# The routed attention of four samples as one row of 32 head pairs, with the projections cut into units between them

### Which function is being tuned?

```python
x = x + slot_attention(cond, ctx, layernorm(x))      # 4 samples x 1024 tokens x 512, 3 rounds
# then, with x_in = layernorm(x), a routed transformer layer on the 256 best tokens of each sample:
scores = x_in @ w_router
_, idx = top_k(scores, 256)
x_sel = take_along_axis(x_in, idx[:, :, None], axis=1)
h = rmsnorm(x_sel, g1)
q, k, v = moveaxis((h @ W_qkv.T).reshape(4, 256, 3, 16, 32), 2, 0)
att = einsum('bqhd,bkhd->bhqk', q, k) / sqrt(32)
att = softmax(where(triu(ones((256, 256)), 1), -inf, att))
o = einsum('bhqk,bkhd->bqhd', att, v).reshape(4, 256, 512)
x_attn = o @ W_out.T
h2 = rmsnorm(x_sel + x_attn, g2)
x_ff = silu(h2 @ W1.T) * (h2 @ W2.T) @ W3.T          # hidden width 1365
out = x + x_in.at[idx].set(x_sel + x_attn + x_ff)
```

### What does the change do?

The 32 head pairs of the four samples become one unrolled row. The projections of the neighbouring samples are cut into units: T and N transpose a tile of normalised rows, Q makes 128 query or key columns, V a tile of values, O a tile of the output projection. These stand between the steps of the pairs and take turns on three PSUM banks (5 to 7). The fourth sample's pairs have only the output projection and second transposes of the third, and the first feed-forward chunk, between them. The scores of every pair now go to banks 0 and 1, the transposes to 2 and 3, the values to 4. On ScalarE the copy of pair n now stands ahead of the exponentials of pair n + 2. The weights for queries and keys are scaled and split, and the first sample's rows are gathered, normalised and transposed, within the last slot round. The sums of squares for the first normalisation are no longer made on VectorE; GpSimd works the row scale out of the variance. The last sample's final tiles, its scores and its token ranking are spread over the first two samples' pairs. The feed-forward network is one unrolled sequence of 22 chunks with no break between the halves, and its first chunks are loaded and split during the fourth sample's pairs. Many buffers move to other places in SBUF.

The diff, cut to its core:

```diff
+    wqk = [at("wqk_h", [P, C, 2 * D], 64 * KB, f32r), at("wqk_l", [P, C, 2 * D], 32 * KB, f32r)]
+    wv = [at("wv_h", [P, C, D], 0, f32r), at("wv_l", [P, C, D], 48 * KB, f32r)]
+    wo = [at("wo_h", [P, C, D], 8 * KB, f32r), at("wo_l", [P, C, D], 56 * KB, f32r)]
+    qk = at("qk", [P, 2, 8, CAP], 16 * KB)
+    yy0 = at("yy0", [P, QT, D], 80 * KB)
+    hn = at("hn", [P, QT, D], 84 * KB)
+    hT = [at("hTh", [P, C, CAP], 88 * KB, f32r), at("hTl", [P, C, CAP], 92 * KB, f32r)]
+    stg_l = at("stg_l", [P, NT, D], 96 * KB)
+    yyr = at("yyr", [P, (B - 1) * QT, D], 112 * KB)
+    prb = at("prb", [P, 3, 2, 3 * P], 128 * KB)
+    pT = at("pT", [P, 2, 2, 3 * P], 137 * KB)
+    oT = [at("oTh", [P, C, CAP], 144 * KB, f32r), at("oTl", [P, C, CAP], 148 * KB, f32r)]
...
+    PAIRS = B * HP
...
+    CHUNKS = 2 * FC
+    UNITS = ([("T", 0, 0), ("T", 0, 1)] + [("Q", 0, u) for u in range(8)] + [("V", 0, 0), ("V", 0, 1)]
+             + [("T", 1, 0), ("T", 1, 1)] + [("Q", 1, u) for u in range(8)] + [("V", 1, 0), ("V", 1, 1)]
+             + [("T", 2, 0), ("T", 2, 1), ("O", 0, 0), ("O", 0, 1)] + [("Q", 2, u) for u in range(4)]
+             + [("N", 0, 0), ("Q", 2, 4), ("N", 0, 1)] + [("Q", 2, u) for u in range(5, 8)] + [("V", 2, 0), ("V", 2, 1)]
+             + [("O", 1, 0), ("O", 1, 1), ("T", 3, 0), ("T", 3, 1), ("Q", 3, 0), ("N", 1, 0), ("N", 1, 1)]
+             + [("Q", 3, u) for u in range(1, 8)] + [("V", 3, 0), ("V", 3, 1)]
+             + [("O", 2, 0), ("O", 2, 1), ("N", 2, 0), ("N", 2, 1)])
+    UNIT_BANK = {x: 5 + (k + 1 if k < 2 else k - 1) % 3 for k, x in enumerate(UNITS)}
+    UNIT_BANK.update({("O", B - 1, 0): 2, ("O", B - 1, 1): 3, ("N", B - 1, 0): 7, ("N", B - 1, 1): 4})
...
-        with sp.Fori(0, 2) as h:
-            for ch in range(FC):
-                r = ch % RING
-                before = RING + h * FC + (ch - RING if ch >= RING else last_in_place(r) - FC)
-                sp.wait_ge(sem("fw_split"), 3 * (before + 1))
-                sp.nop(nofuse=True)
-                sp.dma_start(wst1[:, r, :, :], a["w1T"][:, cut(ch)].rearrange("(c p) n -> p c n", p=P))\
-                    .then_inc(sem(f"fw_in{r}"), 16)
...
-                sp.dma_start(wst3[:, r, :], a["w3T"][cut(ch), :]).then_inc(sem(f"fw_in{r}"), 16)
-    def routed_pe(pe):
+        sp.wait_ge(sem("vq_done"), B * QT)
+        for m in range(CHUNKS):
+            ch, r = m % FC, m % RING
+            if m >= RING:
...
+        def bank_free(x):
+            if unit_before(x):
+                pe.wait_ge(sem(unit_read(unit_before(x))[0]), unit_read(unit_before(x))[1])
+        def T(q, t):
+            bank_free(("T", q, t))
+            pe.wait_ge(sem("hn_ready"), q * QT + t + 1)
+            tr(hn[:, t, :], bank(UNIT_BANK["T", q, t])).then_inc(sem("tr_h"), 1)
+        def Q(q, u):
+            bank_free(("Q", q, u))
+            if u == 0:
+                pe.wait_ge(sem("h_split"), q * QT + QT)
+                pe.wait_ge(sem("w_split"), 2 + C)
+            if q == 0 and u == 2:
+                pe.wait_ge(sem("down_read"), AHEAD + ALL_TILES - 2)
+            for c in range(C):
+                last = mm3(pe, bank(UNIT_BANK["Q", q, u])[:, 0:CAP], pair(wqk, ALL, c, cut(u)), pair(hT, ALL, c, ALL),
+                           c == 0, c == C - 1)
+            last.then_inc(sem("qk_done"), 1)
...
+    def routed_pe(pe, T, Q, V, O, N):
+        def scores(n):
+            q, i = divmod(n, HP)
             if i == 0:
                 pe.wait_ge(sem("qk_read"), q * 8 + 8)
-            if i >= 2:
-                pe.wait_ge(sem("masked_ready"), q * HP + i - 1)
-            for h in (2 * i, 2 * i + 1):
+            if n >= 1:
+                pe.wait_ge(sem("masked_ready"), n)
+            else:
+                pe.wait_ge(sem("down_read"), AHEAD + ALL_TILES)
+            for g in range(2):
+                h = 2 * i + g
                 r, e = 32 * (h % 4), h // 4
                 rows_ = slice(r, r + HD)
-                out = bank(h % 4)
-                nc.tensor.matmul(out[:, 0:P], qk[rows_, e, 0:P], qk[rows_, 4 + e, 0:P], start=True, stop=True)
-                last = nc.tensor.matmul(out[:, P:3 * P], qk[rows_, e, P:CAP], qk[rows_, 4 + e, :],
+                nc.tensor.matmul(bank(g)[:, 0:P], qk[rows_, q % 2, e, 0:P], qk[rows_, q % 2, 4 + e, 0:P],
+                                 start=True, stop=True)
+                last = nc.tensor.matmul(bank(g)[:, P:3 * P], qk[rows_, q % 2, e, P:CAP], qk[rows_, q % 2, 4 + e, :],
                                         start=True, stop=True)
             last.then_inc(sem("att_done"), 1)
...
+        def values(n):
+            q, i = divmod(n, HP)
+            pe.wait_ge(sem("pT_ready"), n + 1)
+            if i == 0:
+                pe.wait_ge(sem("vq_read"), q * QT + QT)
+            if n >= 2 and n % 2 == 0:
+                pe.wait_ge(sem("o_split"), n // 2)
+            for g in range(2):
+                h = 2 * i + g
+                r = 32 * (h % 4)
                 cs = cut(h, HD)
-                p_ = pT[:, i % 2, h % 2, :]
-                out = bank(6 + e // 2)[r:r + HD, :]
-                o = e % 2 * CAP
-                nc.tensor.matmul(out[:, o:o + CAP], vt[:, 0, cs], p_[:, 0:CAP], start=True, stop=False)
-                last = nc.tensor.matmul(out[:, o + P:o + CAP], vt[:, 1, cs], p_[:, CAP:], start=False, stop=True)
+                p_ = pT[:, n % 2, g, :]
+                out = bank(4)[r:r + HD, :]
+                nc.tensor.matmul(out[:, 0:CAP], vt[q % 2][:, 0, cs], p_[:, 0:CAP], start=True, stop=False)
+                last = nc.tensor.matmul(out[:, P:CAP], vt[q % 2][:, 1, cs], p_[:, CAP:], start=False, stop=True)
             last.then_inc(sem("o_done"), 1)
-        def attend(q):
-            for i in range(HP):
-                if i + 2 < HP:
-                    scores(q, i + 2)
...
+                    pe.wait_ge(sem("y_ready"), TL + t - 1)
+                last = mm3(pe, bank(t), pair(guT, ALL, m % 2, cut(t)), pair(u3, ALL, m % RING, ALL),
+                           ch == 0, ch == FC - 1)
+            last.then_inc(sem("ff_done"), 1)
+        for u in range(8):
+            Q(0, u)
+        V(0, 0)
+        scores(0)
+        V(0, 1)
+        scores(1)
+        for n in range(PAIRS):
+            q, i = divmod(n, HP)
+            if q < 2 and i == 6:
+                V(q + 1, 0)
+            if q == 2 and i == 6:
+                Q(3, 4); Q(3, 5); Q(3, 6); Q(3, 7)
+            if n + 2 < PAIRS:
+                scores(n + 2)
+            if q == 0:
+                if i == 1:
+                    T(1, 0)
+                if 2 <= i < 6:
+                    Q(1, 2 * i - 4)
+                if i == 7:
+                    V(1, 1)
+            if q == 1:
+                if i == 0:
+                    T(2, 0)
+                if i in (2, 3):
+                    Q(2, 2 * i - 4)
+                if i == 4:
+                    N(0, 0)
+                if i == 5:
+                    Q(2, 5)
+                if i == 7:
+                    V(2, 1)
...
+                T(1, 1)
+            if q == 1:
+                if i == 4:
+                    Q(2, 4)
+                if i == 5:
+                    Q(2, 6)
+            if q == 2:
+                if i == 3:
+                    T(3, 1)
+                if i == 4:
+                    N(1, 0)
+                if i == 5:
+                    Q(3, 2)
+            if n >= 1:
...
+                Q(1, 2 * i - 3)
+            if q == 1:
+                if i == 0:
+                    T(2, 1)
+                if i in (2, 3):
+                    Q(2, 2 * i - 3)
+                if i == 4:
+                    N(0, 1)
+                if i == 5:
+                    Q(2, 7)
+            if q >= 1 and i == 1:
+                O(q - 1, 1)
+            if q == 2:
+                if i == 4:
+                    N(1, 1)
+                if i == 5:
+                    Q(3, 3)
+            if q == 3 and i == 4:
+                N(2, 1)
+        values(PAIRS - 1)
+        up(1, 0)
+        pe.wait_ge(sem("o_split"), B * EB)
+        up(1, 1)
+        O(3, 0); O(3, 1)
+        down(0)
+        up(2, 0); up(2, 1)
+        N(3, 0); N(3, 1)
+        down(1)
+        pe.wait_ge(sem("hf_ready"), B * QT)
+        for m in range(3, CHUNKS):
+            if m == FC:
+                pe.wait_ge(sem("h2_split"), B * QT)
+            up(m, 0); up(m, 1)
+            down(m - 1)
...
+    def routed_act_early(act, normalize):
+        A = nc.scalar
+        def queries_hi():
+            act.wait_ge(sem("qw_in"), 3 * 16)
+            act.wait_ge(sem("upd_done"), ALL_TILES)
+            for c in range(C):
+                A.activation(wqk[0][:, c, :], wqk_st[:, c, :], ACT.Copy, scale=g1c[:, c:c + 1])\
+                    .then_inc(sem("w_hi"), 1)
...
+        def keep(n):
+            act.wait_ge(sem("turned"), n + 1)
+            if n >= 2:
+                act.wait_ge(sem("o_done"), n - 1)
```

(214 more changed lines are left out.)

904 lines of the change are left out of this document (483 added, 421 removed).

### What did one profiled run look like?

The page is one execution under the profiler, slowest core; times in us unless marked ns, Lnnn a source line. Parts: engine busy times, 40 slices in busy tenths (PEclk is TensorE's granted clock), DMA queues, the critical chain, the costliest instruction groups (busy, mean ns, idle before and its releaser), DMA issues.

```text
span 2630.8 us, 31285 instructions
## 1 busy us (share of the span) xinstructions
PE 2379.8 (90%) x11492; PEld 1926.3 (73%) x11492; DVE 1614.4 (61%) x2942; ACT 979.8 (37%) x1637; POOL 1059.4 (40%) x1520
## 2 busy tenths in 40 slices
PE   6988799999989999998999999899999556886997
PEld 3777688888878888877888887788888445654876
DVE  5777565657565675766576677657576665334532
ACT  1555433343334333333334333343334144445332
POOL 0555316161553536254443526363443573223100
PEclk9999899999999999999999999999999868777999
DMA  3576000000230000124000012400000222001330
GB/s 119 206 268 244 29 1 0 1 1 33 96 144 13 9 17 5 53 96 152 5 21 5 9 49 96 152 5 21 5 17 9 104 81 65 1 0 53 101 111 16
DMA packets 87247, 158.49 MB, mean 60 GB/s; under 512 B 12217, under 2 KB 34745, under 8 KB 84030
## 3 DMA queue, kind: packets, MB, share of 16 engines
q1 hardware_dynamic: 82710, 150.26, 16.4%
q0 software_dynamic: 2944, 6.31, 0.8%
q10 hardware_dynamic: 1450, 0.04, 0.0%
HBM read 106.21 MB, written 50.38 MB: 60 GB/s over the span
## 4 chain that ended last, share of the span: by engine, by line
PE 54%; DVE 20%; POOL 10%; issue 5%; ACT 5%; DMA 4%; SPq 0%; ACTq 0%; DVEq 0%; POOLq 0%
PE ps L204 17%; PE ps L206 16%; PE ps L205 16%; DVE moments L1399 4%; DMA ctx<-in_ctx_dram 2%; POOL gT1l L1933 2%; DVE mx L1698 2%; PE ps L970 2%; ACT prob L1315 2%; DVE zTl L1467 1%; DVE prob L1650 1%; DVE slots L1749 1%; DVE tbuf L1736 1%; POOL prb L708 1%; PE ps L964 1%
## 5 line engine op out<-in xcount | busy, mean ns | idle before, releaser
L204 PE MATMUL ps<-zTh,kTl 128*128 128x512 f32 (+1 forms) x912 | 336.3, 369 | 26.5 <-ACT prob L1315 22.5
L206 PE MATMUL ps<-zTh,kTh 128*128 128x512 f32 (+1 forms) x912 | 327.4, 359 | 0.0
L205 PE MATMUL ps<-zTl,kTh 128*128 128x512 f32 (+1 forms) x912 | 327.3, 359 | 0.0
L204 PE MATMUL ps<-vh,prob_lo 128*128 128x512 f32 x768 | 307.4, 400 | 11.5 <-DVE prob_lo L1680 11.5
L206 PE MATMUL ps<-vh,prob_hi 128*128 128x512 f32 x768 | 300.1, 391 | 0.0
L205 PE MATMUL ps<-vl,prob_hi 128*128 128x512 f32 x768 | 299.4, 390 | 0.0
L1467 DVE TENSOR_TENSOR zTl<-ps,zTh 128x512 fp32r<-128x512 f32 x224 | 151.1, 683 | 230.4 <-ACT zTh L1198 230.4
L1835 POOL TENSOR_SCALAR rs_m<-mv_m 128x1 f32<-128x1 f32 x96 | 39.4, 411 | 608.0 <-DVE mv_m L1401 606.0
L204 PEld LDWEIGHTS ps<-zTh,kTl 128*128 128x128 f32 x912 | 174.0, 191 | 60.7 <-ACT prob L1315 26.2
L1315 ACT ACTIVATE prob<-ps,nb 128x1024 f32<-128x1024 f32 x96 | 107.3, 1118 | 295.9 <-DVE nb L1703 295.9
L1180 ACT ACTIVATE zbuf<-slots,rs_m 128x512 f32<-128x512 f32 x96 | 78.4, 816 | 344.3 <-POOL rs_m L1839 344.3
(11 more groups left out here) (298 smaller groups left out, 5794.7 us busy)
## 6 DMA issues: line engine op xcount, KB each, us to landing
ctx<-in_ctx_dram SPq DMA_DIRECT2D x8, 1024.0 KB, 11.4
slots<-in_x_dram SPq DMA_DIRECT2D x8, 1024.0 KB, 11.6
stg<-in_x_dram SPq DMA_DIRECT2D x8, 1024.0 KB, 10.1
x_d<-stg SPq DMA_DIRECT2D x8, 1024.0 KB, 6.2
kT_d<-kTh SPq DMA_DIRECT2D x6, 1024.0 KB, 4.7
kT_d<-kTl SPq DMA_DIRECT2D x6, 1024.0 KB, 6.7
s_d<-slots SPq DMA_DIRECT2D x6, 1024.0 KB, 4.4
v_d<-vh SPq DMA_DIRECT2D x6, 1024.0 KB, 6.4
```

What stands on the lines that cost most here:

```text
L204: nc.tensor.matmul(out, ll, rh, start=start, stop=False)
L205: nc.tensor.matmul(out, lh, rl, start=False, stop=False)
L206: return nc.tensor.matmul(out, lh, rh, start=False, stop=stop)
```

### What were the times without the change?

| | before |
|---|---|
| time, median of 3 (lowest to highest) | 2639.43 us (2638.29 to 2642.58) |
| time of the profiled execution | 2632.51 us |
| its span | 2630.8 us |
| PE busy | 2379.8 us, 90% |
| DVE busy | 1614.4 us, 61% |
| POOL busy | 1059.4 us, 40% |
| ACT busy | 979.8 us, 37% |
| mean granted TensorE clock | 0.95 of full speed |

### Faster or slower?

Faster: a run takes 3.4% less time than it did.

| | before | after |
|---|---|---|
| time, median | 2638.86 us | 2549.07 us (2547.81 to 2549.85) |
| ratio to before, 95% interval | | 0.9657 (0.9641 to 0.9672) |
| span of the profiled execution | 2630.8 us | 2547.0 us |
| mean granted TensorE clock | 0.950 | 0.968 |

The kernel is 3.4% faster: 90 us by the medians, 83.8 us by the two spans. The two differ because the profiled execution before (2632.5 us) lies 6 us under its median, while the one after (2548.7 us) lies at its median.

A forecast was written before the change was run, and what follows sets the result against it. Slot rounds stay bound by TensorE; behind them no engine is full. First exponentials at 2107 plus 208 give 2315; plus 185, 13 and some 4, a span near 2517 us, scaled to 2526 us, range 2500 to 2565.

The forecast's parts named there:

- The mechanism: From the slot rounds' end to the feed-forward: exponentials start earlier and projections fill the pairs' waits; this stretch took 268 us before.
- The first exponentials come at 2107 us: Behind the slot rounds' end near 2085 us: exponentials start at 2107 instead of 2157.6 us, with less work ahead of them.
- 208 us from the first exponentials to the last values: Row of 32 pairs: matmuls, waits and some low clock take 208 us, so the last values come near 2315 us.
- 182 us of matmuls at full clock: TensorE in the row: 32 pairs at about 3.2 us are 102 us; three projections and small units add 80.
- 26 us for waits and low clock: Rest of the row's 208 us: waits and some low clock left, above all in the fourth sample.
- 185 us of products, 13 us of tail and 4 us of waits behind the row: Behind the last values: feed-forward and last output projection 185 us, tail from the last addition 13, waits on gathers some 4.
- 9 us between the span and the timed runs: Whole kernel: timed runs lie 9 us above the span, so a span near 2517 us becomes 2526 us.
- The strongest way to the other side: In the pairs: units waiting for PSUM banks or copies stall TensorE, 10.3 us a pair, ending near 2645 us; slower 0.03.

### Why was the prediction right in sign and range, and 23 us short?

**The main cause of the gain is the row of pairs that never drains and has the projections between its steps.** With the projections of queries, keys and values put back into one block for each sample, and the row drained at each sample's end, and everything else left as changed, the kernel took 2603.4 us instead of 2549.1: 54 of the 90 us. With the block alone it took 2568.3 us. So, undone in this order, 35 us is the row that no longer drains, and 19 us the units that fill the pairs' waits (22 by the ratios to the kernel before, and 23 by the row itself); no run drained the row with the units left spread. Both act in two ways, as the windows of the row show. TensorE idles less (65 us of the row in the drained kernel, 43 with the block, 32 in the kernel after), and its granted clock rises with it (0.77, 0.83, 0.91), so the same 1162 matmuls take 195, 183 and 171 us. The two levels of the clock show in single rows: from one 512-column product to the next it is 0.42 to 0.43 us at 1.2 GHz and 0.23 us at 2.4 GHz (timeline of TensorE after).

```profile
2342.68 0.63 PE L212 MATMUL ps<-h2Tl,u1h 128*128 128x512 f32 x1
2343.10 0.63 PE L213 MATMUL ps<-h2Th,u1h 128*128 128x512 f32 x1
...
2345.41 0.39 PE L213 MATMUL ps<-h2Th,u1h 128*128 128x512 f32 x1
2345.64 0.39 PE L211 MATMUL ps<-h2Th,u1l 128*128 128x512 f32 x1
```

The Trainium skill, page "TensorE: Matmul & The Clock Gate", section "HAM oscillation — how this bites in real kernels", describes a kernel whose products come in bursts, with waits for transfers between them, and start each burst at the lower clock. Here the waits are for other engines; the three windows agree, with less clock where there is more waiting.

**The rest is the earlier start and the unbroken feed-forward, less what the fourth sample lost.** No run put the old start or the old feed-forward back alone, so this part is read from traces. In the drained kernel, which is 30.3 us shorter than the kernel before by their spans, the first copy of a pair comes 31.5 us earlier and the stretch behind the last copy is 18.1 us shorter; its row is 19.3 us longer, all of it in the fourth sample (48.3 us instead of 25.0), while the other three take 4 us less. In the kernel after, the first copy comes 26.9 us earlier, the row is 38.8 us shorter, and the stretch behind the last copy is again 18.1 us shorter. Nearly all of that last part is how soon feed-forward products follow: after 3.7 us (2338.4 to 2342.1) instead of 21.6 us (2404.1 to 2425.7). From there to the first of the last additions it is 191.8 us against 192.5. TensorE's two waits for split weights, 11.9 us in all, are gone, but the fourth sample's output projection and a new wait of 6.3 us now stand inside.

The fourth sample's pairs grew from 25.0 to 47.5 us. Moving the feed-forward's preparation out of them gave 10.6 us back there and lost 9.5 us behind them, at an unchanged time (2545.3 us, ratio 0.9654 against 0.9657). So about half of that growth is the preparation; the rest was not taken apart (the output projection and second transposes of the third sample now stand there too). ScalarE's exponentials put ahead of its copy again, as before the change, made no clear difference (2552.9 us, ratio 0.968, with overlapping intervals).

Step by step, with the sum as the prediction had it:

- *The mechanism.* The prediction gave two sources, the earlier start and projections that fill the pairs' waits. Both are there, but the larger share of what the runs could undo, 35 us against some 20, hangs on the three drains between the samples, which its working did not name.

- *The first exponentials come at 2107 us.* This is the step that failed. They came at 2130.8 us, 24 us later. The forecast moved work into the last slot round and took that round's end, about 2085 us, as fixed, and the exponentials as 22 us behind it. The last slots were written at 2102.8 us instead of 2083.6, and the exponentials came 28.0 us behind that. Timelines of VectorE, before and after, the last write of the eleventh round and that of the twelfth:

```profile
1941.67 0.74 DVE L1749 SCALAR_TENSOR_TENSOR slots<-tbuf,rs_p,bp_row 128x512 f32<-128x512 f32 x1
...
2083.60 0.75 DVE L1749 SCALAR_TENSOR_TENSOR slots<-tbuf,rs_p,bp_row 128x512 f32<-128x512 f32 x1 [0.53 <-POOL rs_p L1837]
```

```profile
1950.69 0.74 DVE L2118 SCALAR_TENSOR_TENSOR slots<-tbuf,rs_p,bp_row 128x512 f32<-128x512 f32 x1
...
2102.80 0.75 DVE L2118 SCALAR_TENSOR_TENSOR slots<-tbuf,rs_p,bp_row 128x512 f32<-128x512 f32 x1 [0.53 <-POOL rs_p L2212]
```

- *What the 19 us are.* The last round, which took the new work in, grew from 141.9 to 152.1 us, 10.2 us more; in six variants that all have this work in it, it took 151.5 to 153.7 us. The other 9.0 us were there at the end of the eleventh round, and the change puts no computation before that point. The profiled executions of those variants reached that point anywhere from 1943.1 to 1949.8 us, so much of it is how one execution differs from another. How much, if any, the change costs there stays open: there is one trace of the kernel before, of an execution 6 us under its median.

- *What lengthened the last round and its exit.* In the last round GpSimd was busy for 69.0 us instead of 52.4, and TensorE for 140.8 instead of 133.5. TensorE stood 6.2 us for one gelu remainder from GpSimd, whose queue had gathers and row scales ahead of it. Behind the round it stood 11.5 us for a copy of the first query units, which ScalarE held behind a normalisation that waited for GpSimd (timeline of TensorE after):

```profile
2080.89 0.76 PE L211 MATMUL ps<-w2h,gT1l 128*128 128x512 f32 x1 [6.22 <-POOL gT1l L2310]
...
2115.53 0.58 PE L211 MATMUL ps<-hTh,wqk_l 128*128 128x256 f32 x1 [11.48 <-ACT qk L599]
```

- *No single wait was the bound.* With the copies freed from that normalisation and the final tiles ahead of the scatter, the first exponentials came 23.4 instead of 28.0 us behind the last slots. But GpSimd's first multiplication, the next step of the same pair, came 33.4 instead of 30.1 us behind them, and the time did not fall (2553.6 us). In the kernel after GpSimd was waiting when the reciprocal came, for 5.6 us. In this variant GpSimd was late, after waits of 6.0 us for a variance and 4.0 us for a gather's indices, because the scatter that writes them had moved right ahead of the gather. With the gelu remainders also ahead of the row scales inside the round it was 2552.1 us. So the start is a chain through several engines, and each new order traded one wait for another. Whether an order without these waits, or less work on GpSimd, would bring the first pair sooner stays open: no run tried either.

- *208 us from the first exponentials to the last values.* It took 211.3 us (2130.8 to 2342.1). The sum held, but by luck, as its parts did not. It had 182 us of matmuls at full clock and 26 us for waits and low clock. In the trace TensorE is busy for 175.7 us at a mean clock of 0.90, by our estimate 158 us of work at full clock and 18 us for the low clock, and it idles for 36 us. The work was too high because a pair was put at 3.2 us: the 40 us that this was read from have 18 us at full clock in them, and eight copies and not six or seven, so 2.3 us a pair. The forecast also read the spacing of the pairs before as 7.3 us from two entries of the chain, which skipped a pair between them. The copies of the fourth sample show 25.0 us for seven spacings, 3.6 us each. The loop of a pair was thus half as long as thought. The row cost much before because it drained and because of the low clock, and less because of slow pairs. The fourth sample, which the forecast took as a lighter one, is hardly shorter than the others.

- *185 us of products, 13 us of tail and 4 us of waits behind the row, 202 in all.* It took 204.9 us, of which the tail was 13.1. That size was right.

- *9 us between the span and the timed runs.* Each execution takes 1.7 us longer than its own span, in the kernel before (2632.5 against 2630.8) as after (2548.7 against 2547.0). The rest of the 9 us was that the profiled execution of the kernel before was faster than its median. Carrying it over put 7 us too much into the forecast and hid part of the miss: by spans it was 2517 against 2547, 30 us. Those are 24 us at the first exponentials, 3 in the row and 3 behind it.

- *The strongest way to the other side*, units that stall TensorE inside every pair until a pair takes 10.3 us, did not come. A pair takes 6.5 us on average (201.8 us over 31 spacings).

### What carries over to other kernels?

When several engines take turns on short pieces, look at the places where the row of pieces drains before you look at one piece: with the same work between them, 35 us hung on three drains and some 20 us on spreading the units. Work that is moved ahead into a busy stage lengthens that stage (here the last round, by 10 us), so its end is not a fixed point of a forecast. An earlier first instruction is worth nothing until the whole loop of the first piece can run, and putting a queue in another order can trade one wait for another: a gather right behind the scatter that it reads from cost GpSimd 4.0 us. Before two traces are compared at a late time, align them at a point that the edit does not touch: the same unchanged slot rounds ended up to 8 us apart in these executions.

### What did the runs show of the hardware that was not expected?

A one-column operation of GpSimd takes more than twice as long while VectorE reads two large operands from SBUF. The rows below are GpSimd's power operations in the last round (timeline of GpSimd after), and the two remainders of the query weights on VectorE that overlap the last two:

```profile
2064.25 0.57 POOL L2212 TENSOR_TENSOR rs_p<-rs_p,minus_half 128x1 f32<-128x1 f32 x1
...
2072.52 1.55 POOL L2212 TENSOR_TENSOR rs_g<-rs_g,minus_half 128x1 f32<-128x1 f32 x1
...
2076.71 1.40 POOL L2212 TENSOR_TENSOR rs_p<-rs_p,minus_half 128x1 f32<-128x1 f32 x1
```

```profile
2072.38 1.25 DVE L796 SCALAR_TENSOR_TENSOR wqk_l<-wqk_st,g1c,wqk_h 128x1024 fp32r<-128x1024 f32 x1
...
2076.42 1.25 DVE L796 SCALAR_TENSOR_TENSOR wqk_l<-wqk_st,g1c,wqk_h 128x1024 fp32r<-128x1024 f32 x1
```

In these rows the operation takes 0.57 us by itself and 1.55 and 1.40 us beside the 1.25 us remainders; it ends only after they do. The Trainium skill, page "SBUF — State Buffer", section "Who interferes with whom", states that a VectorE instruction with two SBUF inputs and a GpSimd instruction that reads SBUF exclude each other, and that the later one waits until the other is done; the trace agrees. The weights' remainders, put into the last round, thus delay the row scales of that round, by 1.0 and 0.8 us in these two places.
